# A modulated attention and expert block: the second norm folded into the projection weights, a new order of work, and the unit vectors' scaling split between two engines

## The edit

The second norm is no longer applied to the tokens. Gamma and the removal of the mean go into the weights of queries, keys and gates once (`fold_weights`), beta becomes a bias row, and the factor 1/std is multiplied in when the projection leaves PSUM (`prep_qkv`). So `norms_hn`, its transposes and `prep_xnT` go. GpSimd no longer scales queries and keys by 1/norm in one instruction (`unit_qk`): it scales the keys, and VectorE the queries (`unit_q`). ScalarE takes over the copy of the gates' transpose (GQT). The order on SyncE, GpSimd and VectorE and the tables of steps are new.

```diff
-    HEAT_START = (6, 20, 8, 4)
-    QKV_STEPS = ((2, 3, 4, 5), (0, 2, 3, 4), (0, 2, 3, 4))
-    H_STEP, HN_STEP, H1_STEP, HN1_STEP = 13, 15, 0, 1
-    GATE_STEPS, CSUM0_STEP = (6, 5, 5, 5), 7
-    GT_STEP, TURN_STEPS = 8, ((10, 11), (9, 10), (9, 10))
-    PROJ_STEP = 1
-    H2T_STEPS = (0, 7, 7, 4)
-    LOGIT_STEPS = (0, 8, 8, 6)
-    RANK_STEPS = (0, 12, 12, 8)
-    TURN_W_STEPS = (0, 11, 11, 7)
-    HEAT_STEPS = ((8, 9, 12, 14), (6, 11, 14), (6, 11, 13, 14), (2, 3, 5, 7, 9, 10, 11, 12, 13, 14, 15))
+    HEAT_START = (4, 16, 8, 4)
+    QKV_STEPS = ((2, 3, 4, 5), (0, 1, 3, 4), (0, 1, 3, 4))
+    H_STEP, H1_STEP = 14, 1
+    GATE_STEPS, CSUM0_STEP = (6, 5, 5, 4), 7
+    GT_STEPS, TURN_STEPS = (9, 8, 8), ((10, 11), (9, 10), (9, 10))
+    PROJ_STEPS = (0, 2, 2, 1)
+    H2T_STEPS = (0, 7, 7, 5)
+    LOGIT_STEPS = (0, 11, 11, 7)
+    RANK_STEPS = (0, 15, 13, 9)
+    TURN_W_STEPS = (0, 15, 13, 8)
+    HEAT_STEPS = ((8, 9, 12, 13, 15), (6, 8, 12, 13), (6, 8, 12, 14), (2, 3, 6, 8, 10, 11, 12, 13, 14, 15))
...
-            return key[0] == "q" or key[0:2] == ("qkv", 0) or (key[0] == "mod" and key[1:] != (0, 0))
+            return key[0] in ("q", "gate", "mod", "bias", "weight") or key in (("h", 0), *(("qkv", 0, tt) for tt in range(TT)))
...
             sp.dma_start(wv[:], w_v).then_inc(s_wqkv, 16)
+            with nc.allow_non_contiguous_dma(reason="small column loads"):
+                sp.dma_start(gam[:], gamma.rearrange("(d a) -> d a", a=1)).then_inc(s_affine, 16)
+                sp.dma_start(bet[:], beta.rearrange("(d a) -> d a", a=1)).then_inc(s_affine, 16)
+            for b in range(1, B):
+                sp.dma_start(xin[:, b], xs[:, b]).then_inc(s_x[b], 16)
             for lane in range(LANES):
 
                 src = w_o.rearrange("(i j d) n -> j i d n", i=QUADS, j=LANES)[lane]
                 for i in range(QUADS):
                     r0 = 32 * lane + HD * i
                     sp.dma_start(wo[r0:r0 + HD, :], src[i]).then_inc(s_wo, 16)
-            for b in range(1, B):
-                sp.dma_start(xin[:, b], xs[:, b]).then_inc(s_x[b], 16)
-            sp.wait_ge(pads_ready, 1)
-            sp.dma_start(xrows[E * CAP:E * CAP + UNUSED * P].rearrange("(i p) c -> p i c", p=P), pads[:, 0:UNUSED]
-                         ).then_inc(unused_stored, 16)
             sp.dma_start(bo[:], b_o.partition_broadcast(P)).then_inc(s_bo, 16)
...
             load_weights(1)
             for i in range(1, QUADS):
                 expand(0, i)
+            sp.wait_ge(pads_ready, 1)
+            sp.dma_start(xrows[E * CAP:E * CAP + UNUSED * P].rearrange("(i p) c -> p i c", p=P), pads[:, 0:UNUSED]
+                         ).then_inc(unused_stored, 16)
             for b in range(B - 1):
                 n = NW // B * b
-                for m in (2, 3, 4):
-                    load_weights(n + m)
-                for i in range(QUADS):
+                load_weights(n + 2)
+                load_weights(n + 3)
+                for i in range(QUADS - 1):
                     expand(b + 1, i)
+                load_weights(n + 4)
+                expand(b + 1, QUADS - 1)
                 load_weights(n + 5)
...
-                power(rstd[:], ve[:], var_ready, 2 * b + which + 1).then_inc(rstd_ready, 1)
+                power((rstd, rstdh)[which][:], ve[:], var_ready, 2 * b + which + 1).then_inc(rstd_ready, 1)
+
+            def gate_products():
+
+                pool.wait_ge(s_gates, 32)
+                g.tensor_tensor(sq[:, 0].rearrange("p (a h d) -> p a h d", a=2, h=HEADS),
+                                wqk.rearrange("p (a h d) -> p a h d", a=2, h=HEADS),
+                                gqk[:].unsqueeze(2).to_broadcast([P, 2, HEADS, HD]), ALU.mult).then_inc(products_ready, 1)
...
             def unit_qk(b):
 
                 pool.wait_ge(rn_ready, b + 1)
-                q = proj[:, :, 0:2 * D].rearrange("p t (g d) -> p t g d", d=HD)
-                g.tensor_tensor(q, q, yr[:].rearrange("p (t g) -> p t g", t=TT).unsqueeze(3).to_broadcast(
-                    [P, TT, NG, HD]), ALU.mult).then_inc(qn_ready, 1)
+                k = proj[:, :, D:2 * D].rearrange("p t (g d) -> p t g d", d=HD)
+                g.tensor_tensor(k, k, yr[:].rearrange("p (t g) -> p t g", t=TT)[:, :, HEADS:NG].unsqueeze(3
+                                ).to_broadcast([P, TT, HEADS, HD]), ALU.mult).then_inc(kn_ready, 1)
...
+            pool.wait_ge(s_wqkv, 48)
+            gate_products()
             norm(0, 0)
+            value_columns()
             norm(0, 1)
             norm(1, 0)
+            gated(0)
             norm(1, 1)
-            gated(0)
             g.memset(hid[:], 0.0)
             g.memset(h2x[:], 0.0)
             pad_ids((NK + E) * P, 1)
             squares(1, 0)
+            squares(1, 1)
             weights(0)
-            squares(1, 1)
             weights(1)
             unit_qk(1)
...
-            copy_mods(1, MODS_FIRST)
+            copy_mods(0, 2)
+            act.wait_ge(s_affine, 32)
             act.wait_ge(wgate_ready, 1)
+            a.activation(wscaled, wproj[:, 0:QKG], ACT.Copy, scale=gam[:, 0:1]).then_inc(wscaled_ready, 1)
+            r = full("bias")
+            a.activation(bias[:], r[:, 0:QKG], ACT.Copy).then_inc(ring_free_act, 1)
+            r = full("weight")
+            a.activation(wproj[:, 0:QKG], r[:, 0:QKG], ACT.Copy).then_inc(ring_free_act, 1)
+            copy_mods(2, MODS_FIRST)
+            r = full("h", 0)
+            a.activation(hT.rearrange("p t d -> p (t d)"), r[:], ACT.Copy).then_inc(ring_free_act, 1)
             for tt in range(TT):
                 r = full("qkv", 0, tt)
-                a.activation(sq[:, tt], r[:, 0:2 * D], ACT.Square).then_inc(sq_ready, 1)
-                a.activation(proj[:, tt], r[:, 0:PROJ], ACT.Copy).then_inc(ring_free_act, 1)
+                act.wait_ge(qk_ready, tt + 1)
+                a.activation(proj[:, tt, QKG:PROJ], r[:, QKG:PROJ], ACT.Copy).then_inc(ring_free_act, 1)
+                a.activation(sq[:, tt], proj[:, tt, 0:2 * D], ACT.Square).then_inc(sq_ready, 1)
...
+                    if s == GATE_STEPS[b]:
+                        r = full("gate", b)
+                        if b >= 1:
+                            act.wait_ge(fused_ready, b)
+                        a.activation(GQT[:], r[:], ACT.Copy).then_inc(ring_free_act, 1)
...
-            def norms_hn(b):
-
-                normalize(hn, hh, mv, rstd, rstd_ready, 2 * b + 2).then_inc(hn_ready, 1)
-
             def prep_hT(b):
                 r = full("h", b)
                 if b >= 1:
                     dve.wait_ge(ring_full, USE[("qkv", b - 1, TT - 1)] + 1)
                 v.tensor_copy(hT.rearrange("p t d -> p (t d)"), r[:]).then_inc(ring_free, 1)
 
-            def prep_xnT(b):
+            def prep_qkv(b, tt):
+                dve.wait_ge(rstd_ready, 2 * b + 2)
                 if b == 0:
-                    dve.wait_ge(s_small, 64)
-                r = full("hn", b)
-                v.tensor_scalar(xnT.rearrange("p t d -> p (t d)"), r[:], gam[:, 0:1], bet[:, 0:1], ALU.mult,
-                                ALU.add).then_inc(ring_free, 1)
-
-            def prep_qkv(b, tt):
-                if b >= 1:
+                    dve.wait_ge(*freed("bias"))
+                else:
                     dve.wait_ge(gv_ready, b)
                     dve.wait_ge(ring_full, USE[("kT", b - 1)] + 1)
                 r = full("qkv", b, tt)
-                v.tensor_copy(proj[:, tt], r[:, 0:PROJ]).then_inc(ring_free, 1)
+                last = v.scalar_tensor_tensor(proj[:, tt, 0:QKG], r[:, 0:QKG], rstdh[:, tt:tt + 1], bias[:],
+                                              ALU.mult, ALU.add)
+                if b == 0:
+                    last.then_inc(qk_ready, 1)
+                else:
+                    v.tensor_copy(proj[:, tt, QKG:PROJ], r[:, QKG:PROJ]).then_inc(ring_free, 1)
...
+            def unit_q():
+                q = proj[:, :, 0:D].rearrange("p t (g d) -> p t g d", d=HD)
+                v.tensor_tensor(q, q, yr[:].rearrange("p (t g) -> p t g", t=TT)[:, :, 0:HEADS].unsqueeze(3
+                                ).to_broadcast([P, TT, HEADS, HD]), ALU.mult).then_inc(qn_ready, 1)
...
             for b in range(1, B - 1):
                 n = NW // B * b
+                prep_qkv(b + 1, 0)
                 fuse(b - 1)
-                prep_qkv(b + 1, 0)
                 value_operand(b, QUADS - 1)
+                prep_qkv(b + 1, 1)
                 post_x1(b - 1)
-                prep_qkv(b + 1, 1)
+                prep_qkv(b + 1, 2)
                 post_center(b - 1)
-                prep_qkv(b + 1, 2)
+                prep_qkv(b + 1, 3)
                 post_norm(b - 1)
-                prep_qkv(b + 1, 3)
                 weights(n)
-                prep_gqt(b)
                 prep_rn(b + 1)
                 prep_dots(b + 1)
+                unit_q()
                 post_h2(b - 1)
                 weights(n + 1)
                 prep_gates(b + 1)
```

(222 more changed lines are left out.)

2 lines of the change are left out of this document (removed).

## What the kernel has to compute

```
h  = layernorm(x) * (1 + ca) + sa                   # first norm, modulated
xn = layernorm(h) * gamma + beta                    # second norm, inside the attention
q, k = l2norm(xn @ w_q), l2norm(xn @ w_k)           # 16 heads of 8
v    = h @ w_v
w    = (0.5 + 0.5*tanh((q.k - 0.27)*15)) * gate(q.g_q) * gate(k.g_k)
x  = x + ga * ((w @ v) @ w_o + b_o)
h  = layernorm(x) * (1 + cb) + sb
x  = x + gb * experts(h)      # 8 experts, top 2 by h @ Ws + bs, silu(h@Wg)*(h@Wu) @ Wd
```

## Where the time went without the edit

| | |
|---|---|
| time, median of 3 (lowest, highest) | 324.92 us (323.87, 325.25) |
| the profiled execution: its time, its span | 324.71 us, 323.0 us |
| PE, DVE, ACT, POOL busy | 261.4, 190.6, 178.8, 136.4 us |
| mean granted TensorE clock, share of full speed | 0.907 |
| longest single wait of a tanh for scores | 9.4 us |

### Its profile

The page is one execution under the profiler, slowest core; times in us unless marked ns, Lnnn a source line. Parts: engine busy times, 40 slices in busy tenths (PEclk is TensorE's granted clock), DMA queues, the critical chain, the costliest instruction groups (busy, mean ns, idle before and its releaser), DMA issues.

```text
span 323.0 us, 6095 instructions
## 1 busy us (share of the span) xinstructions
PE 261.4 (81%) x1714; PEld 151.5 (47%) x1714; DVE 190.6 (59%) x650; ACT 178.8 (55%) x294; POOL 136.4 (42%) x179
## 2 busy tenths in 40 slices
PE   3698649997898963998984989978899999999700
PEld 1364214332433320433321332237898999999700
DVE  7879542878679680479431625528884545555336
ACT  2263534897685970587793666944354555555300
POOL 6212611373236146054857311743377744444500
PEclk9999896999998987799795887999999999999955
DMA  4300264413351005340125430112222432201164
GB/s 114 100 1 0 64 160 104 115 51 100 92 147 40 11 1 139 98 103 24 55 72 141 106 100 0 60 45 60 77 85 87 116 84 68 70 34 35 42 243 156
DMA packets 25688, 25.81 MB, mean 80 GB/s; under 512 B 6152, under 2 KB 18504, under 8 KB 25656
## 3 DMA queue, kind: packets, MB, share of 16 engines
q1 hardware_dynamic: 21416, 19.62, 22.8%
q0 software_dynamic: 2272, 4.72, 4.4%
q10 hardware_dynamic: 1968, 1.07, 1.1%
HBM read 10.75 MB, written 6.78 MB: 54 GB/s over the span
## 4 chain that ended last, share of the span: by engine, by line
PE 44%; DVE 19%; POOL 10%; SPq 9%; issue 9%; DMA 6%; ACT 2%; POOLq 0%; DVEq 0%; ACTq 0%
PE AV L1392 7%; PE S L1537 7%; PE S L1379 4%; SPq L440 4%; SPq L441 3%; POOL xrows L605 3%; PE AV L1524 3%; PE R L1342 3%; PE S L1505 3%; PE R L1524 2%; DMA KA<-qkT 2%; PE S L1510 2%; PE S L1507 2%; PE S L1509 2%; PE S L1506 2%
## 5 line engine op out<-in xcount | busy, mean ns | idle before, releaser
L767 ACT ACTIVATE tanh<-S 128x1024 f32<-128x1024 f32 x128 | 121.4, 1043 | 48.4 <-PE S L1379 48.2
L1392 PE MATMUL AV<-tanh,gvz 128*32 128x512 f32 x512 | 79.4, 671 | 0.0
L679 POOL DMA_INDIRECT yrows<-proj,qkT x39 | 37.3, 957 | 35.1 <-DVE proj L1302 31.6
L1379 PE MATMUL S<-QA,KA 32*128 32x512 f32 x256 | 38.2, 542 | 16.8 <-DMA KA<-qkT 14.6
L1379 PEld LDWEIGHTS S<-QA,KA 32*128 32x128 f32 x256 | 14.5, 198 | 79.0 <-ACT tanh L767 33.0
L788 ACT ACTIVATE sg<-S 128x344 f32<-128x344 f32 x39 | 17.8, 458 | 42.5 <-PE S L1510 42.5
L1293 DVE SCALAR_TENSOR_TENSOR hid<-sg,qkT,S 128x344 f32<-128x344 f32 x39 | 22.3, 572 | 29.9 <-ACT sg L788 29.6
L605 POOL DMA_INDIRECT xrows<-h2x,addr x32 | 31.2, 975 | 18.7 <-DVE h2x L1069 9.2
L532 POOL TENSOR_TENSOR rstd<-ve,mhalf 128x4 f32<-128x4 f32 x12 | 12.6, 1046 | 61.5 <-DVE ve L858 61.5
L1537 PE MATMUL S<-wd,hidT 128*128 (+1 forms) x234 | 32.7, 276 | 0.0
L1537 PEld LDWEIGHTS S<-wd,hidT 128*128 128x128 f32 (+1 forms) x234 | 29.2, 191 | 0.2 <-issue 0.2
(11 more groups left out here) (230 smaller groups left out, 483.6 us busy)
## 6 DMA issues: line engine op xcount, KB each, us to landing
QA<-qkT SPq DMA_DIRECT2D x60, 64.0 KB, 2.1
KA<-qkT SPq DMA_DIRECT2D x60, 64.0 KB, 2.1
qkT<-xrows SPq DMA_DIRECT2D x39, 66.0 KB, 1.9
wraw<-in_L_ffn_Wg SPq DMA_DIRECT2D x8, 172.0 KB, 2.6
wraw<-in_L_ffn_Wu SPq DMA_DIRECT2D x8, 172.0 KB, 2.3
xin<-in_L_attn_x SPq DMA_DIRECT2D x4, 256.0 KB, 3.1
wd<-in_L_ffn_Wd SPq DMA_DIRECT2D x8, 128.0 KB
room<-yrows SPq DMA_DIRECT2D x4, 256.0 KB, 4.5
```

The source lines that it names most:

```text
L679: pool.indirect_dma_start(yrows, bass.IndirectOffsetOnAxis(ap=xg.bitcast(I32)[:, j % XRING, D:D + 1], axis=0), yv[:, j % YRING], None).the ...
L767: a.activation(tanh[:, n % 4], S[:, n % SPAIRS], ACT.Tanh, bias=-THRESHOLD * SHARPNESS, scale=SHARPNESS).then_inc(tanh_ready, 1)
L1379: last = mm(S[:, n % SPAIRS, u], KA[r0:r0 + 32, i, kt * P:(kt + 1) * P], QA[r0:r0 + 32, i, :], start=True, stop=True)
L1392: last = mm(AV[32 * lane:32 * lane + 32, :], gvz[:, kt, i, lane], tanh[:, n % 4, lane % 2], start=s == 0, stop=s == STEPS - 1)
```

## Measured

Run time went down by 9.4%.

The changed kernel takes 295.19 us (293.40 to 295.63) against 325.09 us of the kernel before beside it: the ratio is 0.9056, with a 95% interval of 0.8996 to 0.9116, so the change saves 29.9 us by the medians. The profiled execution took 293.4 us with a span of 291.6 us. The prediction said 309 us, between 301 and 318: the direction is right, the size is about half.

The account below looks back on a forecast made before the run. Until about 213 us the attention stage binds, paced by ScalarE's tanh, which idle 48.2 us for scores. Savings 7 + 8 + 3 + 1 - 3 = 16 us give 309 us, between 301 and 318.

Parts of the forecast that it names:

- The queue's waits: SyncE's queue, attention stage: expansions of first sequence's quad 1, third and fourth sequence come earlier, saving 7, 8 and 3 us.
- The fold and the rest: Preparation: fold removes normalization, transposes and eviction per sequence, mostly off the path, 1 us; GQT copies and later steps, minus 3.
- The later steps: Later steps of logits and ranks may delay the expert stage; together with GQT's four copies on ScalarE, minus 3 us.
- The split of the scaling: Preparation: splitting the scaling shortens GpSimd's step, mostly making room off the path; no size of its own.
- The experts: Expert stage after attention: itself untouched, though later logits and ranks may delay it.
- The way to slower: Fixed order makes VectorE or ScalarE wait for late pieces, gaps only move, folded weights lengthen start 4 us: 329 us; slower 0.05.
- The pace of the tanh: Attention stage: ScalarE's tanh should set the pace, 128 of 1043 ns being 133.5 us.

## Afterwards

### Why the prediction was right in direction and wrong in size

The main cause of the saving is the order of SyncE's queue. In the kernel before, the operands of a quad or a sequence were split and ready, but the queue that expands them stood at an unrelated wait: for GpSimd's pads until 37.4 us, and for GpSimd's split of expert weights until about 121 and 166 us. The operands had been ready at 28.7, 109.1 and 159.0 us, and their first transfers were issued at 42.1, 121.5 and 166.1 us. VectorE's last split of the operands and SyncE's first transfer of them, three times (the kernel before; start and duration):

```profile
27.96 0.68 DVE qkT L950
42.06 0.57 SPq L440
...
108.42 0.69 DVE L950 TENSOR_TENSOR qkT<-R,qkT 128x512 fp32r<-128x512 f32 x1 [1.94 <-ACT qkT L724]
121.50 0.48 SPq L440
...
158.30 0.69 DVE L950 TENSOR_TENSOR qkT<-R,qkT 128x512 fp32r<-128x512 f32 x1 [1.81 <-ACT qkT L724]
166.09 0.48 SPq L440
```

Between 37.4 and 42.1 us the queue issued the pads' store and the loads held back behind it. With the queue's order alone changed, the kernel took 303.7 us instead of 325.1; with the old order put back into the changed kernel it took 347.3 us.

- **The queue's waits (right, somewhat low).** The prediction gave 7, 8 and 3 us to three delayed expansions, 18 together. Measured alone, the new order of the queue gives 21.4 us, of which moving the wait for the pads gives 8.2 (10.4 by the ratio). The gaps of the tanh ahead of these operands were 5.3, 9.4 and 5.0 us, so the last two were priced below their own length, and nothing was added for the time behind them. There TensorE ran at the lower of its two levels (granted clock 0.50, 1.2 GHz, in the 4 us behind the first and the second delayed start). Matmuls of zeros in the gaps held it at 1.00 there, left the waits nearly as they were and made the kernel before 3 us faster (ratio 0.9919, 0.9886 to 0.9952). This agrees with the Trainium skill, "TensorE: Matmul & The Clock Gate", section "HAM oscillation — how this bites in real kernels", which says that waits for a DMA between groups of matmuls make TensorE start the next group at the half rate.
- **The fold and the rest (the step that failed).** The sum gave the fold 1 us at the start and nothing on the path later, since its work "mostly makes room off the path", and took off 3 us for the later steps and ScalarE's copy: minus 2 us together. Measured, all that is not the queue's order is worth plus 8.5 us (303.7 to 295.2 us): this is 10.5 of the 13.9 us by which the forecast fell short. The two profiled executions lie further apart, 12.7 us: the first tanh starts at 29.5 instead of 33.0 us, the attention stage takes 149.5 instead of 160.5 us, the experts 1.8 us more. Some of the first is spread, as the first tanh starts at 31.4 to 33.1 us in five traces with the old start and at 28.8 to 29.5 us in three with the new one. The second norm's work was not off the path: TensorE takes its pieces in a fixed order, so where its transposes waited, the scores and tanh behind them waited too. With only the queue changed TensorE still waited 3.3 us for the normalized tokens and 3.2 us for the bank that their transposes share, and the tanh stood still for 3.2 us in the first quad and 3.6 us at the start of the third sequence. In the changed kernel these waits are absent, and neither gap reaches 1 us.
- **The later steps (priced as a loss, which they are only without the fold).** With the later steps of logits, ranks and row weights, and VectorE's order to match, added to the new queue without the fold, the kernel took 309.0 us, 5.3 us more. The gaps of the tanh at step 9 of the second and third sequence fell from 5.4 and 5.5 to 1.9 us each, but the second norm then came later and held TensorE for 4.2 us. In the changed kernel, which has both, these gaps are 2.5 us each and there is no second norm to wait for. That the fold is what takes the loss away is a reading of these traces and not shown by a run; how the 8.5 us divide between fold, steps and ScalarE's copy stays open, as neither the fold with the old steps nor the copy alone was run.
- **The split of the scaling (worth nothing).** It was said to shorten GpSimd's step and make room. With GpSimd scaling both queries and keys again, in the second to fourth sequence, the changed kernel took 294.1 us (0.9021, 0.8978 to 0.9064) against 295.2 (0.9056, 0.8996 to 0.9116). GpSimd's instruction fell from 2.00 to 1.11 us, but VectorE's share took 1.57 us beside it and delayed a copy that frees the bank for the same transposes.
- **The experts (right).** From the last tanh to the end it is 111.1 us before and 112.6 after, 1.5 us more in these two traces.
- **The way to slower (did not happen).** The start was to lengthen by 4 us, and pieces waiting in line were to move the gaps elsewhere. The first tanh came 2.0 us earlier, and the largest gap of a tanh left is 5.0 us, in the fourth sequence. The changed kernel with the old queue was slower, 347.3 us, but by another path than this one: SyncE's queue waited for GpSimd's splits of weights, up to 25.3 us at a time.
- **The pace of the tanh (misread, without effect on the sum).** The prediction set 128 tanh of 1043 ns to 133.5 us; these instructions overlap in the trace, and their busy time is 121.4 us.

### What to carry to other kernels

When a queue issues transfers for two purposes, look at what it waits for ahead of each transfer on the path, and compare the time of the first issue with when the transfer's own data was ready: here 13.4, 12.4 and 7.1 us lay between the two, and reordering the queue, with no work removed, was worth 21.4 us. Work that is "off the path" by engine time may still be on it where an engine takes its pieces in a fixed order, so taking out a stage can pay by the waits in line that go with it. Parts of such a change are not additive: the later steps lost 5.3 us without the fold, and the new order of the queue, worth 21.4 us in the kernel before, was worth 52 us in the changed one.

### What the runs showed of the hardware

VectorE's multiply of 128x512 by a broadcast factor took 0.69 us while GpSimd was idle, at the start, and 1.57 us when GpSimd made the same kind of multiply (1.11 us) at the same time. The changed kernel, VectorE's and GpSimd's halves of the scaling (duration ns min/median/max, first and last start; VectorE's minimum is the one at 23.2 us, GpSimd's next instruction started at 25.0; the multiply of the keys right behind it, of the same shape and with GpSimd still idle, took 0.69 us too):

```profile
L976 DVE TENSOR_TENSOR proj<-proj,yr x4: 685/1566/1568, 23.2 to 125.3; 128x512 f32<-128x512 f32 x4
```

```profile
L577 POOL TENSOR_TENSOR proj<-proj,yr x3: 1113/1114/1181, 48.9 to 125.2; 128x512 f32<-128x512 f32 x3
```

The Trainium skill, "GPSIMD Engine Reference", section "Specifications", says that GpSimd shares its way into SBUF with VectorE and contends with VectorE's instructions of two SBUF inputs. The trace agrees: 1.57 against 0.69 us. The slowdown fell on VectorE, as GpSimd's half took 1.11 us, a little over half of the 2.00 us that GpSimd took for both halves. Splitting such an operation between these two engines saved 0.4 us of these 2.00.
